# Causal mask of the third query tile's scores: from a TensorE matmul to VectorE's maximum

**Profiler page.** The page is one execution under the profiler, slowest core; times in us unless marked ns, Lnnn a source line. Parts: engine busy times, 40 slices in busy tenths (PEclk is TensorE's granted clock), DMA queues, the critical chain, the costliest instruction groups (busy, mean ns, idle before and its releaser), DMA issues.

```text
span 1096.2 us, 19759 instructions
## 1 busy us (share of the span) xinstructions
PE 1069.2 (98%) x7244; PEld 602.2 (55%) x7244; DVE 861.1 (79%) x1735; ACT 773.6 (71%) x1486; POOL 520.9 (48%) x915
## 2 busy tenths in 40 slices
PE   4999999999999999999999999999999999999998
PEld 3565664458544584446734476445854468444673
DVE  6986988798748985689857997579975898668975
ACT  4797994489826887279863798448982688727984
POOL 2045361563715636265443746256371563626533
PEclk9999999999999999999999999999999999999999
DMA  9494005920129102571037410292013910256101
GB/s 325 164 99 96 1 13 97 115 85 15 36 50 157 39 2 40 80 123 39 4 53 98 92 40 13 59 114 84 17 36 55 151 39 2 41 82 83 40 22 59
DMA packets 87553, 75.67 MB, mean 69 GB/s; under 512 B 44704, under 2 KB 69280, under 8 KB 86944
## 3 DMA queue, kind: packets, MB, share of 16 engines
q1 hardware_dynamic: 87456, 74.41, 37.1%
HBM read 31.98 MB, written 8.40 MB: 37 GB/s over the span
## 4 chain that ended last, share of the span: by engine, by line
PE 83%; ACT 6%; DVE 4%; POOL 3%; DMA 2%; issue 1%; SPq 0%; POOLq 0%; DVEq 0%
PE banks L464 23%; PE banks L601 20%; PE banks L642 16%; PE banks L721 5%; PE banks L481 5%; PE banks L580 4%; PE banks L702 4%; ACT arena L931 3%; PE banks L576 2%; POOL arena L1462 2%; PE banks L587 2%; ACT banks L911 2%; PE banks L498 1%; DMA xT<-xh_buf 1%; PE banks L435 1%
## 5 line engine op out<-in xcount | busy, mean ns | idle before, releaser
L911 ACT ACTIVATE banks<-banks,mix,scl 128x384 f32<-128x384 f32 (+2 forms) x384 | 248.5, 649 | 16.2 <-POOL mix L1437 10.3
L642 PE MATMUL banks<-proj_ones,arena 128*128 128x257 f16 (+1 forms) x1792 | 241.6, 273 | 0.0
L601 PE MATMUL banks<-xT,fcT 128*128 128x512 f16 x1024 | 227.8, 379 | 1.8 <-ACT xh_buf L869 1.4
L642 PEld LDWEIGHTS banks<-proj_ones,arena 128*128 128x128 f16 x1792 | 169.5, 97 | 41.2
L1428 POOL TENSOR_TENSOR xh_buf<-xh_buf 128x512 f32<-128x512 f32 x120 | 152.5, 1271 | 66.9 <-ACT xh_buf L869 65.7
L931 ACT ACTIVATE arena<-banks,scl 128x1280 f32<-128x1280 f32 x128 | 162.9, 1330 | 13.1 <-PE banks L702 9.5
L464 PE MATMUL banks<-xT,qkT 128*128 128x512 f16 x768 | 167.9, 379 | 0.0
L601 PEld LDWEIGHTS banks<-xT,fcT 128*128 128x128 f16 x1024 | 99.0, 98 | 122.6 <-ACT xh_buf L869 5.5
L1217 DVE TENSOR_REDUCE mix<-banks 128x1 f32<-128x384 f32 (+3 forms) x240 | 141.4, 614 | 18.6 <-PE banks L587 16.3
L1437 POOL TENSOR_SCALAR mix<-mix,scl 128x1 f32<-128x1 f32 (+1 forms) x288 | 76.4, 266 | 167.3 <-DVE mix L1217 129.6
L874 ACT ACTIVATE banks<-banks,scl 128x512 f32<-128x512 f32 x128 | 84.8, 662 | 75.2 <-PE banks L601 74.0
(11 more groups left out here) (166 smaller groups left out, 1466.1 us busy)
## 6 DMA issues: line engine op xcount, KB each, us to landing
stacks<-xh_buf SPq DMA_DIRECT2D x96, 128.0 KB, 5.2
stacks<-split_buf SPq DMA_DIRECT2D x96, 128.0 KB, 7.2
out_dram<-arena SPq DMA_DIRECT2D x32, 256.0 KB, 2.0
xr_buf<-in_L_attn_x_dram SPq DMA_DIRECT2D x7, 1024.0 KB, 9.6
resid<-in_L_attn_x_dram SPq DMA_DIRECT2D x28, 256.0 KB, 4.9
stacks<-in_L_ffn_w_fc_dram SPq DMA_DIRECT2D x1, 4096.0 KB, 26.4
arena<-in_L_ffn_w_proj_dram SPq DMA_DIRECT2D x1, 4096.0 KB, 14.6
mix<-norm_row SPq DMA_DIRECT2D x8, 256.0 KB, 4.6
```

The lines of the kernel that those rows point to most:

```text
L601: mm = pe.matmul(banks[:, UP_BANKS[f % NUB], :], fcT[:, c, f * P:(f + 1) * P], xT[:, part, c, :], start=(c == 0 and part == 0), stop=(c == ...
L642: mm = pe.matmul(banks[:, DOWN_BANKS[h], 0:cols.stop - cols.start], hid[:, part, f, t * P:(t + 1) * P], proj_ones[:, f, cols], start=(f == ...
L911: mm = nc.scalar.activation(block, block, ACT.Exp, scale=col(EXP_SCALE), bias=exp_bias[:, i, h0 + k:h0 + k + 1], accum_out=row_sum[:, i, h ...
```

**Timings so far.**

- median of 3 runs: 1098.62 us
- the profiled execution: 1097.94 us, span 1096.2 us
- granted TensorE clock, mean: 0.999
- PE busy: 1069.2 us (98%)
- DVE busy: 861.1 us (79%)
- ACT busy: 773.6 us (71%)
- POOL busy: 520.9 us (48%)
- chain that ended last: PE 83%, ACT 6%, DVE 4%, POOL 3%, DMA 2%

**Computes.**

```python
xn = _layernorm(x, axis=-1)
# attention, per batch and head
scores = jnp.einsum('bhqd,bhkd->bhqk', q, k) / math.sqrt(dk)
causal = jnp.tril(jnp.ones((S, S), dtype=bool))
scores = jnp.where(causal[None, None], scores, -jnp.inf)
attn = jax.nn.softmax(scores, axis=-1)
...
# feed-forward: up 512 -> 2048, exact gelu, down 2048 -> 512
g = _silu(_L0_ffn_ref(xn, w_fc, w_proj))
x = x + s * g
```

**Patch.** The rounds of the third query tile (i = 2) in head groups two to four join `WIDE`. From the second batch on, their scores are made by one matmul of 384 columns without the mask matmul behind it, and VectorE takes the maximum of these 384 columns with the fused add of the mask's last 384 columns, which also writes the masked scores back to the bank. That is 12 rounds in each of 7 batches. The order of the rounds and the matmuls given between them stay.

```diff
-WIDE = [r for r in range(NR) if ROUNDS[r][0] == NT - 1]
 SHORT = [r for r in range(NR) if ROUNDS[r][0] == 0]
+WIDE = [r for r in range(NR) if ROUNDS[r][0] == NT - 1 or (ROUNDS[r][0] == NT - 2 and r >= SHORT[1])]
...
                     if r in WIDE and not first:
-                        scores = banks[:, S_BANKS[r], :]
-                        nc.vector.tensor_tensor_reduce(scores, scores, mask_row[:], 1.0, MASKED, ALU.add, ALU.max,
+                        keys = (i + 1) * P
+                        scores = banks[:, S_BANKS[r], 0:keys]
+                        nc.vector.tensor_tensor_reduce(scores, scores, mask_row[:, S - keys:S], 1.0, MASKED, ALU.add, ALU.max,
                                                        row_max[:, i, h0:h0 + 1]).then_inc(max_ready, 1)
```

**Forecast.** The prediction took TensorE to bound the score rounds, with ScalarE close behind. From 1098.6 us it took 5.0 us for 84 mask matmuls and added 0.5 us for bank waits: 1094.1 us, range 1091.8 to 1098.2 us.

**Outcome.** The edit hardly moved the run time (-0.47%).

The changed kernel takes 1093.36 us (median of 5 runs, 1092.5 to 1094.34) against 1098.62 us (1097.71 to 1099.49): 5.26 us less, ratio 0.9953 with a 95% interval of 0.9938 to 0.9967. The interval's nearer end is 0.33% faster, so the gain is clear of noise. The forecast was 1094.1 us.

What follows compares the result with a forecast made beforehand.

Steps and rivals of the forecast that it cites:

- TensorE sets the pace of the score rounds: In each batch's score rounds TensorE is the limit, busy for the whole of both 8 us stretches, ScalarE close behind.
- A mask matmul costs its slot of 0.06 us, not its listed 0.22: On TensorE, each of 84 removed mask matmuls saves 0.06 us of a stream without gaps, 5.0 us in all.
- VectorE's load hardly changes: On VectorE, the fused add and maximum at 384 columns takes an estimated 0.57 us, against 0.550 us for the plain maximum.
- Each maximum comes 0.14 us later because of the accumulator read, and ScalarE sees it: In the changed rounds the accumulator read delays each VectorE maximum about 0.14 us, and this reaches ScalarE through GpSimd.
- The five score banks keep that delay from TensorE: With five score banks in turn, TensorE should rarely see the later maximum of about 0.14 us.
- 0.5 us off for TensorE at a bank: Towards the rounds' end TensorE may now and then wait at a bank, taking 0.5 us off the gain, whole kernel.

**Why the prediction was right.**

The main cause is the issue slot of the mask matmul in a TensorE stream without gaps. The change takes 84 such matmuls out, and with them alone put back, beside the fused maximum, the kernel took 1098.02 us against 1097.86 us for the kernel before on the same chip. At 0.056 us each they are 4.7 of the 5.26 us by which the change is faster.

- **TensorE sets the pace of the score rounds: right.** It was read from a TensorE busy for the whole of each 8 us stretch, with ScalarE at 7.57 to 7.80 us. With the mask matmul issued twice in the 84 rounds the kernel got slower by 4.88 us, to 1102.74 us, so nothing absorbs a matmul more there.
- **A mask matmul costs its slot of 0.06 us, not its listed 0.22: right.** The slot is the distance of starts in the timeline. From batch to batch the kernel went from 130.06 to 129.38 us, 0.056 us for each of 12 matmuls, 4.7 us in all, where 5.0 us was forecast from starts that are listed to 0.01 us. With the mask matmul issued twice it is 0.057 us by the batches and 0.058 us by the medians. The Trainium skill, in "TensorE: Matmul & The Clock Gate", section "Back-to-back issue gap", gives columns / 2.4 + 2.5 ns for the isolated gap of a single matmul at the higher clock, which is an estimate of 56 ns for 128 columns; the traces, with a granted clock of 1.00 in these stretches, agree. The same section gives about 81 ns for 128 columns in a sustained stream of weight load and matmul pairs; 84 of those would be an estimate of 6.8 us, and the 4.7 us measured from batch to batch disagree.
- **VectorE's load hardly changes: right.** The fused form at 384 columns was estimated at 0.57 us and measured 0.574 us, against 0.550 us for the plain maximum. VectorE is busy 1.2 us longer over the kernel.
- **Each maximum comes 0.14 us later because of the accumulator read, and ScalarE sees it: right in size, though not by one read's length.** From a maximum to GpSimd's bias for it, one instruction adds half: the read starts before the fused operation's listed end. In the changed kernel a fused operation starts at 637.14 and its bias at 637.85, 0.71 us; before, a plain maximum starts at 639.35 and its bias at 639.99, 0.64 us. The delay is 0.07 us, and the medians of the 84 rounds (0.72 and 0.65 us) say the same. But VectorE's next work also starts later, and so the delay grows. With the mask matmul left out and the plain maximum kept, the exponential starts 1.82 us after its score matmul on average of the 84 rounds; in the changed kernel it is 1.95 us, 0.13 us more. The Trainium skill, in "VectorE: DVE Perf Modes", section "⚠️ Two Vector instructions with no wait between them", says that an operation that also writes out its accumulator is two instructions; the trace agrees, with 84 more reads, of 140 ns.
- **The five score banks keep that delay from TensorE: right.** With the plain maximum in place of the fused one, and no mask matmul, the kernel took 1093.75 us and 129.40 us for a batch, against 129.38 us after the change. With a small copy ahead of each of the 84 maxima it took 1092.73 us, though the exponentials then started 0.32 us later still and ScalarE waited 14.9 us for its bias in place of 11.0.
- **0.5 us off for TensorE at a bank: wrong.** The term was taken from the little time that ScalarE has free. TensorE's wait for banks freed by ScalarE is 2.0 us before, after, and in all four experiments, and all of it lies in the first batch, where the change does nothing; the 0.5 us of waiting that the prediction quotes for this shape is one of these waits. ScalarE was busy for 7.98 us of one 8 us stretch after the change and still held nobody up. The term measures zero. The room did shrink, though. From the second batch on, the shortest time from the end of ScalarE's work on a bank to the next score matmul in it was 0.36 us before. After the change it is 0.14 us once and at least 0.35 us otherwise. With the copy ahead of the maxima it was 0.06 us in every batch, the same as in the first batch's real waits. So the worry looked in the right direction, and the change stayed short of it.

The terms make 4.7 us by the batches, and the forecast's 5.0 - 0.5 comes to nearly that by luck: one term was a little high and the other should not have been there, and the two errors partly cancel. The medians differ by 5.26 us. The profiled executions show 0.56 us of a once-only wait for a transposed token tile in the kernel before and 0.14 us of an earlier start after; whether the medians' last 0.6 us is such scatter is not settled, and 4.7 us lies within the measured interval (a ratio of 0.9957).

**What to carry to other kernels.**

Price a matmul that is removed from a gapless TensorE stream by the distance to the next start, not by its listed duration or its weight load: here 0.056 us, 0.22 us and 0.10 us. Moving its work to VectorE cost no time here, where a plain maximum was already there to carry it: the fused operation took 24 ns more, and the exponentials started 0.13 us later, which the banks absorbed. An engine that was nearly full beside the limiting one was no cost by itself. Look at whether the limiting engine's wait for it is in the trace, in the batches where the change acts, and at the time between a buffer's release and its next use: that room went from 0.36 to 0.14 us at its narrowest, and the next change of this kind may find none.

**What the runs showed of the hardware.**

- VectorE's fused add and maximum with its accumulator read follows itself closely. At 384 columns the read starts 0.47 us after the operation (637.07 after 636.60), before that operation's listed end, and the next fused operation starts at 637.14. So the durations of 0.56 and 0.14 us don't add up; the pair passes in 0.54 us there, and in 0.47 us two rounds later (638.30 to 638.77).
- The columns removed cost less than in proportion: the fused operation takes 701 ns at 512 columns and 574 ns at 384. An estimate from these two, if the rest is in proportion to the columns: some 190 ns don't depend on them (574 - 3 x 127).
- Two 128-column matmuls in a row, each with a weight load of 0.10 us of its own, still pass at 0.05 to 0.06 us each (640.91, 640.97, 641.02), behind a score matmul with a slot of 0.17 us. A short run of them hides its loads; a long one was not tried.
